# A fifth exponential buffer, earlier stores and returns, and four output buffers in an attention stage

**Profiler page.** One profiled execution on the slowest core, in us unless ns is written; L12 is line 12 of the kernel. 1 busy time (PEld: TensorE's weight loads), 2 busy tenths in 40 slices (PEclk: granted clock), 3 DMA queues, 4 the chain that ended last, 5 costly groups with the idle time before them and its releaser, 6 DMA issues.

```text
span 2402.8 us, 62635 instructions
## 1 busy us (share of the span) xinstructions
PE 2323.1 (97%) x24536; PEld 1944.3 (81%) x24536; DVE 1716.0 (71%) x2734; ACT 1130.2 (47%) x1821; POOL 142.4 (6%) x114
## 2 busy tenths in 40 slices
PE   7999999999999999898989899999999999999999
PEld 6888887666666666677767789999998888899999
DVE  7987866676776667677768777767676666766666
ACT  6634443445545554554445454554554444433332
POOL 2311111111110000000000000000000000000000
PEclk9999999999999999999999999999999999999999
DMA  7799998899886878878978988988989898899997
GB/s 277 243 366 331 359 347 303 260 270 269 280 269 215 261 255 264 262 248 268 321 241 279 317 303 320 335 297 337 329 308 344 307 342 311 325 346 386 370 380 288
DMA packets 292890, 728.95 MB, mean 303 GB/s; under 512 B 76832, under 2 KB 109856, under 8 KB 260000
## 3 DMA queue, kind: packets, MB, share of 16 engines
q1 hardware_dynamic: 292480, 726.52, 87.1%
q10 hardware_dynamic: 288, 0.79, 0.1%
HBM read 576.73 MB, written 138.41 MB: 298 GB/s over the span
## 4 chain that ended last, share of the span: by engine, by line
PE 77%; DVE 8%; DMA 6%; issue 5%; ACT 2%; SPq 1%; POOL 1%; DVEq 0%; POOLq 0%; ACTq 0%
PE acc L861 9%; PE acc L864 7%; PE acc L866 7%; PE acc L865 7%; PE acc L886 6%; PE acc L890 6%; PE acc L889 6%; PE acc L862 5%; PE acc L876 4%; PE acc L878 4%; PE acc L879 4%; DMA ready<-left 3%; PE psS L1102 2%; PE psS L1104 2%; PE psS L1103 2%
## 5 line engine op out<-in xcount | busy, mean ns | idle before, releaser
L864 PE MATMUL acc<-right,ahi 128*128 128x258 f16 x1536 | 424.8, 277 | 15.6 <-DVE alo L1877 13.1
L866 PE MATMUL acc<-right,alo 128*128 128x258 f16 x1536 | 424.5, 276 | 0.0
L865 PE MATMUL acc<-right,ahi 128*128 128x256 f16 x1536 | 423.8, 276 | 0.0
L886 PE MATMUL acc<-left,ahi 128*128 128x128 f16 x1536 | 270.6, 219 | 7.5 <-DVE alo L1590 7.5
L889 PE MATMUL acc<-left,ahi 128*128 128x128 f16 x1536 | 270.5, 219 | 0.1
L890 PE MATMUL acc<-left,alo 128*128 128x128 f16 x1536 | 270.5, 219 | 0.0
L1877 DVE SCALAR_TENSOR_TENSOR alo<-en,ahi 128x512 f16<-128x512 f32 x256 | 175.0, 683 | 46.1 <-ACT ahi L1477 46.1
L864 PEld LDWEIGHTS acc<-right,ahi 128*128 128x128 f16 x1536 | 152.1, 99 | 50.9 <-DVE alo L1877 20.6
L1477 ACT ACTIVATE ahi<-en 128x512 f16<-128x512 f32 x256 | 158.8, 624 | 57.1 <-DVE en L1862 53.6
L861 PE MATMUL acc<-left,en 128*128 128x512 f16 x512 | 180.2, 379 | 0.0
L861 PE MATMUL acc<-left,ahi 128*128 128x512 f16 x512 | 180.2, 379 | 0.0
(11 more groups left out here) (240 smaller groups left out, 6545.6 us busy)
## 6 DMA issues: line engine op xcount, KB each, us to landing
adj<-in_adj_t SPq DMA_DIRECT2D x192, 512.0 KB, 5.9
adj<-ready SPq DMA_DIRECT2D x96, 1024.0 KB, 7.4
en<-ready SPq DMA_DIRECT2D x96, 1024.0 KB, 7.5
adj<-in_adj_t SPq DMA_DIRECT2D x32, 1024.0 KB, 8.2
en<-in_adj_t SPq DMA_DIRECT2D x32, 1024.0 KB, 8.8
en<-ready SPq DMA_DIRECT2D x64, 512.0 KB, 5.4
sent<-en SPq DMA_DIRECT2D x112, 256.0 KB, 5.2
en<-sent SPq DMA_DIRECT2D x56, 512.0 KB, 6.6
```

Source lines behind the costliest of these rows:

```text
L864: nc.tensor.matmul(acc[:, b, 0:n], hi, m[:, jb, 0:n], start=first, stop=False)
L865: nc.tensor.matmul(acc[:, b, 0:F], hi, m[:, jb, LO:LO + F], start=False, stop=False)
L866: return nc.tensor.matmul(acc[:, b, 0:n], lo, m[:, jb, 0:n], start=False, stop=last)
L886: nc.tensor.matmul(to, hi[:, rows], bhi[:, cols], start=first and i % 2 == 0 and b == 0 and k == 0, stop=False, skip_group_check=True)
```

**Timings so far.**

| what | value |
|---|---|
| time, median of 3 | 2400.11 us (2399.8 to 2400.21) |
| the profiled execution: its time, its span | 2404.61 us, 2402.8 us |
| busy over the span: PE, DVE, ACT, POOL | 97%, 71%, 47%, 6% |
| chain that ended last: PE, DVE, DMA, issue, ACT | 77%, 8%, 6%, 5%, 2% |
| of which the stores `ready<-left` | 3% |
| stores `sent<-en`, 256 KB: issue to landing | 5.2 us, 112 of them |
| returns `en<-sent`, 512 KB: issue to landing | 6.6 us, 56 of them |

**Computes.**

```python
h = relu(layernorm(x)); x = x + L0(h, adj)          # scaled adjacency, two products
h = relu(layernorm(x)); x = x + L1(h, adj)          # attention, below
h = relu(layernorm(x)); x = x + L2(h, adj)          # row-normalised adjacency
h = relu(layernorm(x)); x = x + L3(h, adj)          # two graph convolutions

def L1(x, adj):
    h = x @ weight
    h_norm = h / max(norm(h), 1e-8)
    logits = h_norm @ h_norm.T + log(adj + 1e-8)
    return softmax(logits, axis=1) @ h + bias
```

**Patch.**

- The exponentials get a fifth slot, in a part of `left` that lies free in this sweep; which slot a half pair takes is now worked out (the one used longest ago), and the last eight half pairs use four slots again.
- A store of exponentials is issued in the iteration of `H + 3` instead of `H + 4`, and after the iteration's load of `adj`. The return for `H + 1` is issued in the iteration of `H`, by `fetch_exp`, before the epilogue's transfers. Eight semaphores take the place of four for each.
- The fourth sums get four output buffers instead of two, and each sum's store is issued one half pair sooner.
- In all groups but the first, the residual moves from block 8 to 7, the statistics from 11 to 9, and the normalised rows (`h`) from 17 to 14.

```diff
-        out4 = [left[:, gap + i * QUAD:gap + (i + 1) * QUAD].bitcast(f16) for i in range(2)]
+        out4 = [left[:, end - (5 - i) * QUAD:end - (4 - i) * QUAD].bitcast(f16) for i in range(4)]
+        exp_slots = [expo[:, i, :] for i in range(4)] + [left[:, 6 * SLOTS:6 * SLOTS + HALF * GR]]
...
+        for n in range(NG * NH):
+            last = {s: m for m, s in enumerate(EXP_SLOT)}
+            s = min(range(5 if n < NG * NH - GB * HALF else 4), key=lambda s: last.get(s, s - 5))
+            EXP_SLOT.append(s)
+            EXP_BEFORE.append(last.get(s))
...
-                if not computed(g, HALF * H):
-                    exp_slot_free(sp, g, H)
-                    for a in range(2):
-                        sp.wait_ge(exp_sent[(2 * g + a) % 4], 32 * sent_no(c, 2 * g + a))
-                    rows = sent_rows(c, g) + H % 2 * P
-                    sp.dma_start(expo[:, H % 4, :], sent[rows:rows + P, :]).then_inc(exp_back[H % 4], 16)
+            def fetch_exp(g, H):
+                c = H // 2
+                exp_slot_free(sp, g, H)
+                for a in range(2):
+                    sp.wait_ge(exp_sent[(2 * g + a) % 8], 32 * sent_no(c, 2 * g + a))
+                rows = sent_rows(c, g) + H % 2 * P
+                sp.dma_start(exp_slot(g, H), sent[rows:rows + P, :]).then_inc(exp_back[H % 8], 16)
...
-                if H % 2 == 1 and n >= 7:
-                    store_s4((n - 7) // 2)
-                    if 5 <= (n - 7) // 2 + 3:
-                        load_s2((n - 7) // 2 + 3)
+                if H % 2 == 0 and n >= 6:
+                    store_s4((n - 6) // 2)
+                    if 5 <= (n - 6) // 2 + 3:
+                        load_s2((n - 6) // 2 + 3)
...
-                            before = (g, H - 4) if H >= 4 else (g - 1, H - 4 + NH)
+                            att_half(g, H)
+                            before = (g, H - 3) if H >= 3 else (g - 1, H - 3 + NH)
                             if before[0] >= 0 and is_sent(*before):
                                 send(*before)
-                            att_half(g, H)
+                            after = (g, H + 1) if H + 1 < NH else (g + 1, 0)
+                            if after[0] < NG and not computed(after[0], HALF * after[1]):
+                                fetch_exp(*after)
                             att_extra(g, H)
...
-                if n >= 2:
-                    act.wait_ge(s4_stored[n % 2], 16 * (n // 2))
+                m = s4_before(n)
+                if m >= 0:
+                    act.wait_ge(s4_stored[m % 4], 16 * (m // 4 + 1))
...
-                          {2: ["ev"], 17: ["h"], 26: ["W0"], 27: ["W1"], 29: ["W2"]}]
+                          {2: ["ev"], 14: ["h"], 26: ["W0"], 27: ["W1"], 29: ["W2"]}]
...
-                          {4: ["epi"], 8: ["x"], 11: ["stats"], 17: ["h"], 26: ["W0"], 27: ["W1"], 29: ["W2"]}]
+                          {4: ["epi"], 7: ["x"], 9: ["stats"], 14: ["h"], 26: ["W0"], 27: ["W1"], 29: ["W2"]}]
```

More of the change, by code:

```diff
@@ L160, in build @@
         gap = (NG - 1) * SLOTS
-        out4 = [left[:, gap + i * QUAD:gap + (i + 1) * QUAD].bitcast(f16) for i in range(2)]
-        s2_early = [left[:, gap - (2 - i) * QUAD:gap - (1 - i) * QUAD] for i in range(2)]
-        s2_turns = [own2[:, 0, :], own2[:, 1, :], left[:, gap + 2 * QUAD:gap + 3 * QUAD]]
+        end = NG * SLOTS
+        out4 = [left[:, end - (5 - i) * QUAD:end - (4 - i) * QUAD].bitcast(f16) for i in range(4)]
+        s2_early = [left[:, 5 * SLOTS + i * QUAD:5 * SLOTS + (i + 1) * QUAD] for i in range(2)]
+        s2_turns = [own2[:, 0, :], own2[:, 1, :], left[:, end - QUAD:end]]
+        exp_slots = [expo[:, i, :] for i in range(4)] + [left[:, 6 * SLOTS:6 * SLOTS + HALF * GR]]
         oq = o[:, :, :].rearrange("p b n -> p (b n)")
@@ L208, in build @@
         half_loaded = [sem(f"half_loaded{q}") for q in range(4)]
-        exp_sent = [sem(f"exp_sent{q}") for q in range(4)]
-        exp_back = [sem(f"exp_back{q}") for q in range(4)]
+        exp_sent = [sem(f"exp_sent{q}") for q in range(8)]
+        exp_back = [sem(f"exp_back{q}") for q in range(8)]
         stored = sem("stored")
@@ L274, in build @@
         s4_split = sem("s4_split")
-        s4_stored = [sem(f"s4_stored{i}") for i in range(2)]
+        s4_stored = [sem(f"s4_stored{i}") for i in range(4)]
         x_stored = sem("x_stored")
@@ L384, in sent_no, with exp_slot @@
         def sent_no(g, H):
-            return sum(is_sent(a, b) and b % 4 == H % 4 and (a, b) <= (g, H) for a in range(NG) for b in range(NH))
+            return sum(is_sent(a, b) and b % 8 == H % 8 and (a, b) <= (g, H) for a in range(NG) for b in range(NH))
         def back_no(g, H):
-            return sum(not computed(a, HALF * b) and b % 4 == H % 4 and (a, b) <= (g, H)
+            return sum(not computed(a, HALF * b) and b % 8 == H % 8 and (a, b) <= (g, H)
                        for a in range(NG) for b in range(NH))
-        def exp_slot_free(eng, g, H):
-            g, H = (g, H - 4) if H >= 4 else (g - 1, H - 4 + NH)
-            if g < 0:
-                if H % 4 == 3:
+        EXP_SLOT, EXP_BEFORE = [], []
+        for n in range(NG * NH):
[3 more added lines that the diff above has]
+            EXP_BEFORE.append(last.get(s))
+        EXTRA_LAST = max(n for n in range(NG * NH) if EXP_SLOT[n] == 4)
+        def exp_slot(g, H):
+            return exp_slots[EXP_SLOT[g * NH + H]]
+        def exp_slot_free(eng, g, H):
+            before = EXP_BEFORE[g * NH + H]
+            if before is None:
+                s = EXP_SLOT[g * NH + H]
+                if s == 4:
+                    eng.wait_ge(x_stored, 16 * 4)
+                elif s == 3:
                     eng.wait_ge(acc_ready, at(ALL, ATT - 1, NG - 1, GB, GB))
                 else:
-                    eng.wait_ge(chunk_done, at(PLAIN, ATT - 1, NG - 1, NC - 1, 5 + H % 4))
+                    eng.wait_ge(chunk_done, at(PLAIN, ATT - 1, NG - 1, NC - 1, 5 + s))
                 return
+            g, H = divmod(before, NH)
             if computed(g, HALF * H):
@@ L406, in exp_slot_free, with exp_of, s4_slot, s4_before @@
                 if is_sent(g, H):
-                    eng.wait_ge(exp_sent[H % 4], 32 * sent_no(g, H))
+                    eng.wait_ge(exp_sent[H % 8], 32 * sent_no(g, H))
             else:
                 eng.wait_ge(sim_ready, g * NB + HALF * (H + 1))
-        def exp_of(j):
-            return expo[:, j // HALF % 4, j % HALF * GR:(j % HALF + 1) * GR]
+        def exp_of(g, j):
+            return exp_slot(g, j // HALF)[:, j % HALF * GR:(j % HALF + 1) * GR]
+        S4_LONG = (NG - 1) * NC
+        def s4_slot(n):
+            return n % 4 if n < S4_LONG else 2 + n % 2
+        def s4_before(n):
+            m = n - 1
+            while m >= 0 and s4_slot(m) != s4_slot(n):
+                m -= 1
+            return m
         def sent_rows(g, c):
@@ L505, in store_s4 @@
                 sp.wait_ge(s4_split, n + 1)
-                sp.dma_start(ready[n * P:(n + 1) * P, 6 * QUAD:8 * QUAD], out4[n % 2]).then_inc(s4_stored[n % 2], 16)
+                sp.dma_start(ready[n * P:(n + 1) * P, 6 * QUAD:8 * QUAD], out4[s4_slot(n)]).then_inc(s4_stored[n % 4], 16)
             def send_x(p, g):
@@ L557, in load_fresh @@
                         if c == 6:
-                            for i in range(2):
-                                sp.wait_ge(s4_stored[i], 16 * NG * NC // 2)
+                            for i in range(4):
+                                sp.wait_ge(s4_stored[i], 16 * NG * NC // 4)
                             sp.wait_ge(small_ready, at(SMALL, 1, NG - 1, 2, 2))
@@ L670, in send @@
                     sp.dma_start(to[e * P:(e + 1) * P, :].rearrange("p (b n) -> p b n", b=HALF),
-                                 expo[:, H % 4, :].rearrange("p (b n) -> p b n", b=HALF)[:, :, e * GR // 2:(e + 1) * GR // 2])\
-                        .then_inc(exp_sent[H % 4], 16)
+                                 exp_slot(g, H).rearrange("p (b n) -> p b n", b=HALF)[:, :, e * GR // 2:(e + 1) * GR // 2])\
+                        .then_inc(exp_sent[H % 8], 16)
             def att_half(g, H):
@@ L775, in _ @@
                             sp.wait_ge(s3_stored[i], 16 * NG * NC // 4)
-                        sp.wait_ge(s4_stored[0], 16 * (NG * NC // 2 - 1))
-                        sp.wait_ge(s4_stored[1], 16 * (NG * NC // 2 - 1))
+                        for i in range(4):
+                            sp.wait_ge(s4_stored[i], 16 * (NG * NC // 4 - 1))
                     str_group(p, 0, (p - 1, NG - 1), (p - 1, NG - 2) if p > STR[0] else None)
@@ L1080, in similarity @@
                         last = nc.tensor.transpose(psS[:, j % 2, b * P:(b + 1) * P],
-                                                   exp_of(GB * g + b)[:, k * P:(k + 1) * P], ident32[:, :])
+                                                   exp_of(g, GB * g + b)[:, k * P:(k + 1) * P], ident32[:, :])
                     last.then_inc(sim_ready, 1)
@@ L1084, in similarity @@
```

(28 more changed lines are left out.)

**Estimate beforehand.** PE was taken to bound the attention, its waits leading back to SP's single program. About 15 us of return waits, 12 us of DVE and ACT waits and 1 us of clock made 28 us: 2400 - 28 = 2372 us, range 2357 to 2392.

**Outcome.** Change in run time: -1.8%.

The changed kernel takes 2355.47 us (median of 4 runs, 2352.58 to 2356.16) against 2399.95 us (4 runs, 2394.80 to 2400.21): a ratio of 0.9817, 95% interval 0.980 to 0.9834, 44.5 us less. The profiled execution took 2355.24 us, its span is 2353.4 us.

The account below looks back on a forecast made before the run.

Parts of the forecast that it names:

- the waits of PE that come back: In the attention: about 15 of 20.1 us for returned exponentials and about 12 of 24.2 us for DVE and ACT steps.
- four buffers take them off ScalarE's path: Fourth-sum stores: late ones hold ACT, which has two output buffers, 3% of the chain of waits; four buffers end that.
- The clock term: PE's granted clock, falling from 1.00 to 0.96 late in the attention: a little comes back, perhaps 1 us.
- 15 of the 20.1 us of PE's waits for returns: PE in the attention: returns of exponentials no longer wait out the store's landing, about 15 of 20.1 us back.
- 12 of its 24.2 us for steps of ScalarE and VectorE: PE's waits for DVE and ACT steps of the block pipeline, 13.1 + 6.8 + 4.3 us: about 12 us back.
- the earliest return of a group: Returns of exponentials: each group's earliest still follows fresh stores, so part of PE's waits stays; no separate size given.
- VectorE's smaller slack: DVE, busy 62.75 of 80 us, has less slack in a shorter group, so part of PE's waits stays.
- Sooner normalised rows: Rows normalised three blocks sooner shorten SP's stand for them, 53.6 us in seven waits; no separate gain given.
- The way to the other side: Crowded transfers make adj loads 1 us late in each of eight groups, nothing gained: 2408 us; chance of slower 0.05.

Follow-up runs that it names:

- exponentials alone: The kernel before with only the fifth slot and the sooner stores and returns of exponentials: 2375.17 us, ratio 0.9902.
- sums alone: The kernel before with only the four buffers for the fourth sums and their sooner stores: 2387.43 us, ratio 0.9948.
- both together: The changed kernel with normalised rows, residual and statistics at their old blocks, keeping the exponentials' and sums' parts: 2351.65 us, ratio 0.9792.

**Why the prediction was right in direction and wrong in size.**

The prediction gave 2372 us, a gain of 28 us; measured were 2355.47 us, a gain of 44.5 us. The main cause is what it said: PE stood waiting because SyncE's single program waited for landings of its own stores (96.3 us, with the change 7.3 us), and ScalarE for stores of the fourth sums that SyncE issued late (121.3 us, with the change 3.3 us). What failed are two sizes in its sum: the clock, put at about 1 us, came to 14 to 17 us, and the waits of PE that come back, put at 27 us, came to 33 to 34 us. No work went away: VectorE was busy for 1716.0 us before and for 1715.9 us after.

- **The larger part is that of the exponentials, and most of it is the fifth slot.** In the kernel before, SyncE fetched exponentials into a slot whose store it had issued in the same iteration and stood 96.3 us in 24 waits for landings. With four slots and the old order of stores and returns put back, the changed kernel took 2378.34 us, 22.9 us more. With five slots and the old order it took 2359.58 us: the slot is worth 18.8 us, the new order on top of it 4.1 us. With four slots and the new order it took 2391.74 us: without the slot the new order does harm. The Trainium skill (DMA: Bandwidth & Descriptors, Anatomy of one DMA — SWDGE (gpsimd) path) says, where it follows a transfer that GpSimd issues, that a DMA engine waits on no semaphore, and that the wait is made on the sequencer that issues. The trace agrees for SyncE's transfers: the 96.3 us are SyncE's own waits, and with four slots in the new order they are 111.9 us.
- **The stores of the fourth sums are the second part, and their buffers are not needed for it.** The prediction said that four buffers take them off ScalarE's path. ScalarE's wait for them did go, from 121.3 to 3.3 us, and undoing buffers and sooner store together costs 19.6 us (2375.10 us) and brings 12.2 us of PE's 13.1 us of waits for the low parts back. But with two buffers and the sooner store the kernel took 2354.57 us: the buffers add nothing to the sooner store. With four buffers and the later store it took 2360.14 us, so either alone is nearly enough.
- **The clock term was mis-sized.** The prediction set "a little of the clock besides, perhaps 1 us", without working it out. PE's busy time fell by 16.7 us for the same matmuls, and the granted clock rose from 0.993 to 0.999 over the span, worth 14.4 us. The kernel before showed it in its rows: a clock of 0.96 in a late stretch of 80 us, which by itself is (1 - 0.96) x 80 = 3.2 us, and matmuls 0.18 to 0.22 us apart behind a gap of 2.51 us where 0.11 us is usual. Pauses put into PE's program, in the kernel with the rows at their old blocks, confirm the price: 24 of 1.7 us cost 42.9 us, hardly more than the 41.0 us of standing; 8 of 4.4 us cost 53.0 us for 35.0 us of standing, and PE's busy time rose by 16 us with them and by 0.4 us with the short ones. The Trainium skill (TensorE: Matmul & The Clock Gate, What's actually happening) says that the array's clock is gated by how busy PE has been, between 1.2 and 2.4 GHz; the trace and the long pauses agree.
- **The waits came back more fully than forecast.** The prediction took 15 of the 20.1 us of PE's waits for returns and 12 of its 24.2 us for steps of ScalarE and VectorE, 27 us. Measured are 20.1 us and 24.2 - 9.9 = 14.3 us, 34.4 us; PE's whole idle time fell by 32.7 us. Of the remainder that the prediction kept, the part for "the earliest return of a group" did not show: PE waits for no return any more, as five slots put a whole iteration between a store and the return into its slot. The part for VectorE's smaller slack did: the 9.9 us are waits for its products.
- **Sooner normalised rows were counted as a gain and are a small loss.** They do shorten SyncE's stand (53.6 us in seven waits are gone). But with the other two parts in, PE waits for no transfer there: with the rows, the residual and the statistics at their old blocks the kernel took 2351.65 us, 3.8 us less. Why it is less is not shown. The eight operations in a row on ScalarE (4.0 us) that make VectorE stand 2.30 us and PE 1.62 us in a group are not the reason, for with the old blocks they do the same: VectorE stands 17.0 us for them in the seven groups, against 18.5 us. They are a cost of both: split into two pieces, with VectorE's step one block later than its old place, the same work gave 2343.39 us. Where SyncE still stood for landings (the kernel without the exponentials' part) the sooner rows were worth 9.1 us (2378.34 against 2387.43 us).
- **The way to the other side did not come with the fifth slot, and comes without it.** The prediction feared late loads of the adjacency. In the changed kernel the DMA engines are busy 0.95 of a late stretch, yet neither PE nor VectorE waits for such a load, and SyncE's new stand for younger exponentials, 92.1 us, is off the path: SyncE's waits make up 0% of the chain that ended last. With the new order but four slots the loads did come late: VectorE waited 30.4 us for them in 14 waits, and most of the gain was gone (2391.74 us).

The three parts do not add: exponentials alone gain 24.8 us, sums alone 13.9 us, both together 49.7 us. Some 11 us come only when both stalls are gone. The clock does not show as the reason. PE's busy time, which holds what the clock costs, was 7.7 us lower than before with the exponentials alone, 9.8 us with the sums alone and 13.8 us with both, less than the sum of the two; its idle time was lower by 18.9, 11.6 and 38.2 us, 7.7 us more than the sum. So the surplus lies in the waits, which partly replace each other while one stall is left: with the sums alone PE waits 28.9 us for returns, where it waited 20.1 us before, and with the exponentials alone 15.3 us for the low parts, where it waited 13.1 us. These are single executions, whose times differ by some us from the medians. What the sooner rows lose by their place and what by crowding with the statistics stays open.

**What to carry to other kernels.**

When one engine issues all transfers in order, look in its waits for landings of stores that it has only just issued: one more buffer, which puts an iteration between a store and the next use of its slot, was worth 18.8 us here in the old order of transfers, while issuing sooner without it cost 13.4 us (2391.74 against 2378.34 us). Where PE's stalls come with a granted clock under 1.00, count more than the standing time: 35 us of long pauses cost 53 us. After a gain of this kind test each part by itself again, since a step moved to relieve a queue can be a loss once the queue is free (3.8 us here). And look for a run of operations on ScalarE in the middle of a pipeline for which another engine stands: in two pieces, with VectorE's step behind both, it took 8.3 us less here.

**What the hardware showed that was not expected.**

Pauses of 1.7 us, three in each group, left the granted clock at 1.00, while one pause of 4.4 us a group took it to 0.95 to 0.98 over stretches of 80 us and cost 2.3 us on top of each. DMA engines at 0.95 of a late stretch moved 322 GB/s with no wait of PE or VectorE for a load of `adj`, where they had been busy 0.85 of it at 278 GB/s before.
